# Six of seven units of the next layer's first products issued at the end of a layer

## The diff under test

For layers 0 and 1 the sheets of half 0 are loaded once more behind half 13, and TensorE multiplies units 0 to 5 of the next layer's half 0 (node blocks 0 to 41, whose rows are ready) ahead of the far phase; the layer's last `sums_w` stands behind the first of these units. The next layer counts these units as made, makes only unit 6 of half 0, and loads sheets from half 1 on. `agg_ps` is held over all layers.

```diff
+            made = UNITS - 1 if l else 0
+            loads_before = 0 if l else 1
...
-                ps = tmp.enter_context(psum("agg_ps", [P, 2, 512]))
+                ps = bufs["ps"]
...
+                        def load_sheet(g, k):
+                            sp.dma_start(sheet[:, k, :], adj[g, :, k * per * HALF_COLS:(k + 1) * per * HALF_COLS]
+                                         ).then_inc(sem[f"sheet{k}"], 16)
...
-                            sp.dma_start(sheet[:, k, :], adj[0, :, k * per * HALF_COLS:(k + 1) * per * HALF_COLS]
-                                         ).then_inc(sem[f"sheet{k}"], 16)
-                        for g in range(1, halves):
+                            if l == 0:
+                                load_sheet(0, k)
+                        for g in range(1, halves if last_layer else halves + 1):
                             for k in range(UNITS):
                                 sp.wait_ge(sem["multiplied"], (g - 1) * UNITS + k + 1)
-                                sp.dma_start(sheet[:, k, :], adj[g, :, k * per * HALF_COLS:(k + 1) * per * HALF_COLS]
-                                             ).then_inc(sem[f"sheet{k}"], 16)
+                                load_sheet(g % halves, k)
+                        if not last_layer:
+                            for k in range(UNITS):
+                                sp.wait_ge(sem[f"sheet{k}"], 16 * (halves + loads_before))
...
+                        def unit(rows_in, g, k):
+                            for s in range(per):
+                                b = k * per + s
+                                for c in range(PARTS):
+                                    last = nc.tensor.matmul(ps[:, g % 2, 0:HALF_COLS], rows_in[:, b, c, :],
+                                                            sheet[:, k, s * HALF_COLS:(s + 1) * HALF_COLS],
+                                                            start=(b == 0 and c == 0),
+                                                            stop=(b == NODE_BLOCKS - 1 and c == PARTS - 1), skip_group_check=True)
+                            return last
+
+                        if made:
+                            pe.sem_inc(sem["multiplied"], made)
                         for g in range(halves):
                             for k in range(UNITS):
-                                pe.wait_ge(sem[f"sheet{k}"], 16 * (g + 1))
+                                if g + loads_before:
+                                    pe.wait_ge(sem[f"sheet{k}"], 16 * (g + loads_before))
...
+                                if g or k >= made:
+                                    unit(now, g, k).then_inc(sem["multiplied"], 1)
                                 if k == 1 and g:
                                     sums_w(g - 1)
                                 if k == 3:
                                     rows_t(g)
                                 if k == 5:
                                     rows_w(g)
-                        sums_w(halves - 1)
+                        if last_layer:
+                            sums_w(halves - 1)
+                            return
+                        pe.wait_ge(sem["row_done"], halves - 2)
+                        pe.wait_ge(sem["agg_in"], halves - 1)
+                        for k in range(UNITS - 1):
+                            pe.wait_ge(sem[f"sheet{k}"], 16 * (halves + loads_before))
+                            unit(nxt, 0, k)
+                            if k == 0:
+                                sums_w(halves - 1)
```

More of the change, by code:

```diff
@@ L2495, in dense_layers @@
                 bufs[n] = flat[:, at:at + 4 * D].rearrange("p (b d) -> p b d", d=D)
+            bufs["ps"] = lay.enter_context(psum("agg_ps", [P, 2, 512]))
             w3 = layer3_weights(lay, bufs["nrm"])
```

## The computation

```python
for i in range(3):
    msg = x[src]
    agg = segment_sum(msg, dst, num_segments=N) / denom
    agg = _l2norm(agg)
    out = agg @ Wl[i].T + bl[i]
    out = out + _l2norm(x) @ Wr[i].T
    x = relu(out) if i != 2 else out
```

## Baseline

| | |
|---|---|
| time, median of 3 | 7056.86 us |
| profiled execution, its own span | 8283.1 us |
| PE busy | 6772.3 us (82%) |
| products of the last network (L2360) | 6174 matmuls, 349/352/581 ns min/median/max, 6923.9 to 8272.1 us |
| sheet loads | 294 of 784.0 KB, 4.2 us to landing |
| idle of PE ahead of L2360, mostly for sheets | 33.6 us |

### Profiler output for the unedited kernel

One profiled execution on the slowest core, in us unless ns is written; L12 is line 12 of the kernel. 1 busy time (PEld: TensorE's weight loads), 2 busy tenths in 40 slices (PEclk: granted clock), 3 DMA queues, 4 the chain that ended last, 5 costly groups with the idle time before them and its releaser, 6 DMA issues. The chain is left out here.

```text
span 8283.1 us, 149959 instructions
## 1 busy us (share of the span) xinstructions
PE 6772.3 (82%) x51098; PEld 4970.7 (60%) x51098; DVE 3911.7 (47%) x11484; ACT 2104.7 (25%) x6166; POOL 3351.8 (40%) x3404
## 2 busy tenths in 40 slices
PE   4999768888886888888688888867767766989899
PEld 2555457676775677677567776755555554545455
DVE  7777534444443444444344554446666662112111
ACT  3555312222221222222133333322222220000000
POOL 0000055555554555555455555536666661000000
PEclk6999879999997999999799999975555557999999
DMA  5444355554444544445444444434444445656565
GB/s 152 139 119 126 115 160 145 143 143 140 140 129 148 143 142 140 138 143 147 133 135 138 141 138 136 139 89 124 128 124 124 126 124 187 196 170 198 175 202 161
DMA packets 714971, 1188.63 MB, mean 144 GB/s; under 512 B 258882, under 2 KB 512998, under 8 KB 712163
## 3 DMA queue, kind: packets, MB, share of 16 engines
q0 software_dynamic: 200640, 601.97, 26.1%
q1 hardware_dynamic: 466786, 447.42, 18.0%
q10 hardware_dynamic: 46784, 129.65, 4.4%
HBM read 993.57 MB, written 185.20 MB: 142 GB/s over the span
## 5 line engine op out<-in xcount | busy, mean ns | idle before, releaser
L557 POOL DMA_INDIRECT ring<-parts,src_idx x2496 | 2452.0, 982 | 1950.7 <-PE sums L707 687.1
L1209 PEld LDWEIGHTS hid<-agg,big 128*128 128x128 f32 x9408 | 1155.6, 196 | 140.2 <-issue 105.9
L1209 PE MATMUL hid<-agg,big 128*128 128x128 f32 x9408 | 1190.6, 280 | 58.8 <-issue 43.5
L2360 PE MATMUL agg_ps<-sheet,big 128*128 128x448 f16 x6174 | 1196.4, 354 | 33.6 <-DMA sheet<-adj 33.6
L1170 PE MATMUL y<-big,strong 128*128 128x256 f32 x4704 | 1126.2, 387 | 40.6 <-issue 21.3
L557 POOL DMA_INDIRECT ring<-rows_yh,src_idx x832 | 838.0, 1007 | 565.4 <-issue 220.3
L677 DVE TENSOR_TENSOR acc<-acc,sums 128x128 f32 x624 | 180.3, 289 | 1678.6 <-DMA acc<-in_edge_type 1171.4
L2360 PEld LDWEIGHTS agg_ps<-sheet,big 128*128 128x128 bf16 x6174 | 605.9, 99 | 582.5 <-DMA sheet<-adj 35.8
L1170 PEld LDWEIGHTS y<-big,strong 128*128 128x128 f32 x4704 | 862.7, 191 | 150.9 <-issue 51.4
L1093 ACT ACTIVATE strong<-hid,s_b 128x128 f32<-128x128 f32 x2352 | 665.3, 368 | 892.6 <-PE hid L1209 615.2
L707 PE MATMUL sums<-onehot,ring 128*128 128x64 bf16 x14976 | 614.5, 196 | 284.1 <-issue 211.6
(11 more groups left out here) (377 smaller groups left out, 8497.9 us busy)
## 6 DMA issues: line engine op xcount, KB each, us to landing
sheet<-adj SPq DMA_DIRECT2D x294, 784.0 KB, 4.2
ring<-parts,src_idx POOLq DMA_INDIRECT x2496
adj<-big ACTq DMA_DIRECT2D x7, 5488.0 KB
adj<-acc ACTq DMA_DIRECT2D x7, 5488.0 KB
hp<-parts SPq DMA_DIRECT2D x147, 192.0 KB
relb<-rel_rows ACTq DMA_DIRECT2D x106, 256.0 KB
parts<-cut SPq DMA_DIRECT2D x99, 192.0 KB, 1.8
h<-rows SPq DMA_DIRECT2D x147, 128.0 KB
```

Source lines behind the costliest of these rows:

```text
L557: nc.gpsimd.indirect_dma_start(ring[:, k, 0:YH] if edge_net else ring[:, k, :], None, table, bass.IndirectOffsetOnAxis(ap=src_idx[:, i * R ...
L1209: ins = nc.tensor.matmul(p["hid"][:, bank_at, j * P:(j + 1) * P], w["s1"][:, k, e, j * P:(j + 1) * P], s["agg"][:, k, :], start=(k == 0), ...
L2360: last = nc.tensor.matmul(ps[:, g % 2, 0:HALF_COLS], now[:, b, c, :], sheet[:, k, s * HALF_COLS:(s + 1) * HALF_COLS], start=(b == 0 and c ...
```

## Forecast, written ahead of the run

TensorE bounds inside a layer, a chain of short steps between layers. 13 us less at each of two boundaries, less a new 3 us wait in the last layer, 13 + 10 = 23 us: 7034 us, range 7024 to 7046.

## Timing with the edit

The kernel needs nearly the same time, 0.23% less.

The changed kernel took 7043.13 us (median of 10 runs, 7036.19 to 7048.62) against 7062.4 us of the kernel before (10 runs, 7054.11 to 7063.53): ratio 0.9977, 95% interval 0.9968 to 0.9986, so 0.14 to 0.32% faster.

The account below looks back on a forecast made before the run.

Parts of the forecast that it names:

- That TensorE would end the layer, 25.6 us after its last product: At a layer's end: six moved units (23.8 us) plus sums (under 1.8 us) end the phase, hiding the row chain.
- That each boundary would gain 13 us: Between layers: last product to the next layer's unit 6 end falls from 61.9 us to 49, at each of two boundaries.
- its forecast 10.6 us: Between layers: the far edges were counted at 10.6 us in the boundary's sum of 49.
- The end of the phase: After the moved units: about 3 us, as 4.9 less an estimated 2 for the store to land.
- The start of the layer up to the sum of half 0: In the new phase: transposes, row products and unit 6 at low clock, an estimated 10 us.
- That the loads of x would cost 3 us in the last layer: Last layer: seven x loads (9 us at 362 GB/s) delay half 1's first sheet to 12.5 us, a 3 us wait.
- The strongest way to slower: Moved units at half clock: 126 products at 0.37 us add 23 us per boundary, giving 7080 us; slower overall 0.03.

## Review

### Why the prediction was right in direction and wrong in one size

**Main cause.** The change gains because two waits of TensorE at each layer boundary are used, the one for the first sheets and the one for the last rows, and it returns a third of that at the start of the last layer. Between VectorE's read of a layer's last finished half (its last sum) and of the next layer's first half it took 60.7 and 61.9 us before and 46.3 and 47.1 after: 29.1 us gained. Between the first two sums of the last layer it took 30.4 us before and 39.4 after: 9.0 lost. Net 20.1 us of 7062.4. With only the sheets loaded ahead and no unit moved, the boundaries took 56.4 and 55.6 us, a gain of 10.6 us; with three units moved instead of six, 46.6 and 47.4, so the first three bring 18 us more and the other three nothing.

**That TensorE would end the layer, 25.6 us after its last product.** This held. The moved units ended at 6603.5 us, 25.5 after the last sum began, and the rows' store, issued 12.3 us after it, was hidden. The far phase (the phase between two layers that sums the far edges) began 13.3 us later than before, counted from the last sum (27.6 against 14.3). Of 47.6 us of products moved over two boundaries (12 units of 3.97), units four to six of each only delayed the far phase by what they saved behind it. With three units moved the far phase began 17.3 us after the last sum, 10.3 earlier than with six, and the next layer needed that much more. The first three units are 11.9 us of products, but the store of the last rows, whose sums TensorE makes behind the first of these units, was issued 12.3 us after the last sum and not 9.4 as with no unit moved; the 9.0 us that this leaves at each boundary come to the 18 us over two. Whether making those sums ahead of the units would save these 2.9 us was not run.

**That each boundary would gain 13 us.** It gained 14.4 and 14.7. At the second the far phase took its forecast 10.6 us (6605.6 to 6616.1). The end of the phase took 2.1 us instead of 3: it was 2.8 us shorter than the 4.9 behind the store, where an estimated 2 for the store's landing had been taken off. The start of the layer up to the sum of half 0 took 9.0 instead of 10.

**That the loads of x would cost 3 us in the last layer.** This step was mis-sized, and it is the one that failed. The seven loads of x (3.2 MB, rows that the last layer adds to its result) now stand ahead of the first sheet of half 1, and a new wait of about 3 us was forecast for it; the interval from the sum of half 0 to that of half 1 grew by 9.0 us. The mechanism is as forecast, for with the loads of x issued one behind each sheet, the same bytes, the interval was 30.39 us again and the last network 28.5 us shorter than before instead of 20.1. Three terms of its size were off. The sheet landed 15.4 us into the phase and not 12.5 (6616.1 to 6631.6): the transfers ran at about 295 GB/s while x was loaded, and the forecast had taken 362 from a window in which x and sheets were mixed, which is an estimated 2.0 of these 2.9 us (3.2 MB at either rate). TensorE was at the wait after 9.0 us and not 10, so it waited 6.5 us. And in the wait the granted clock fell from 1.00 to 0.50 (1.2 GHz), so that the next 42 products took 10.39 us instead of 7.95; the forecast had no such term. The 6.5 and the 2.4 us make up the 9.0. By the Trainium skill, "TensorE: Matmul & The Clock Gate", section "HAM oscillation — how this bites in real kernels", a wait of TensorE for a DMA can throttle it so that the products after it start at the low clock. The trace agrees, 0.50 in the window from 6632 to 6636 us. By the Trainium skill, "DMA: Bandwidth & Descriptors", section "Queues, rings and completion order", each DMA engine consumes the descriptors (the single pieces of a transfer) of a ring in ring order, so of the loads that SyncE issues the first is started first. The runs with x ahead of and behind the sheets agree, 39.4 against 30.4 us.

**The strongest way to slower,** the moved units at half clock, did not come: 103 of their matmuls took 19.65 us, 0.19 each, with the granted clock at 1.00 from 6584 to 6603 us. They follow the layer's last products with no wait.

**The time.** Forecast 7034, measured 7043.1. Of the 9 us, 5.5 are the reference, which was 7056.9 in three runs and 7062.4 in the ten of the comparison; the rest is the gain: 23 us forecast, 19.3 between the medians and 20.1 in the trace, where the loss in the last layer was 6 us larger than forecast and the gain at the two boundaries 3 us larger. The two errors partly cancel, so the total came out nearer to the forecast than its terms did.

### What to carry to other kernels

Work moved ahead of a barrier was worth here only what fitted beside the chain that ended the phase anyway: three units fitted, and the next three pushed the phase's end by what they saved after it. Taking work away from the start of a phase also takes away the cover of the loads that start there (9.0 us here): look at what is issued ahead of the first transfer that is now needed, and put that transfer first. The wait put in between dense products cost more than its length, 9.0 us for 6.5, for the products after it ran at half clock.

### What the runs showed of the hardware

Loads of x rows ran the DMA engines at a full share with about 295 GB/s, sheets with 403 to 414 GB/s; the rate from a mixed window (362) was too high for the one and too low for the other. How long the clock stays at 0.50 at a layer's start differs between identical starts: with x behind the sheets, an edit of the last layer alone, the first boundary took 47.87 us against 46.33, and its first 28 products 7.83 us, while 37 took 7.96 us there with x ahead. The granted clock was 0.50 over the first 4.7 us of these products (6181.5 to 6186.2) against the first 1.4 us (6177.3 to 6178.7). That is 1.5 us which no edit explains, and differences between boundaries below about 2 us are not read as effects here.
